# Recommendation model on one core: subtractions in smaller pieces, and one more tile's rows fetched by SyncE

**Profiler page.** The page is one execution under the profiler, slowest core; times in us unless marked ns, Lnnn a source line. Parts: engine busy times, 40 slices in busy tenths (PEclk is TensorE's granted clock), DMA queues, the critical chain, the costliest instruction groups (busy, mean ns, idle before and its releaser), DMA issues.

```text
span 561.6 us, 10915 instructions
## 1 busy us (share of the span) xinstructions
PE 520.1 (93%) x3192; PEld 442.0 (79%) x3192; DVE 265.7 (47%) x522; ACT 229.2 (41%) x504; POOL 395.9 (70%) x417
## 2 busy tenths in 40 slices
PE   1897689999999999999899989999899989999896
PEld 0785679888888889898787869897787869888775
DVE  2976854445453544354443534363443534353442
ACT  3455663424353535343442424343352425334241
POOL 6777877777777777777777777777777777777200
PEclk9999999999999999999999999999999999999999
DMA  7764643333333333333333333333333333333100
GB/s 177 201 182 89 196 75 62 54 54 55 56 57 54 54 57 57 52 54 56 54 54 54 54 54 55 53 53 55 54 54 53 55 54 52 52 54 54 20 1 1
DMA packets 19083, 36.94 MB, mean 66 GB/s; under 512 B 9250, under 2 KB 10274, under 8 KB 19043
## 3 DMA queue, kind: packets, MB, share of 16 engines
q0 software_dynamic: 13120, 26.90, 30.7%
q1 hardware_dynamic: 5826, 9.61, 5.9%
q10 hardware_dynamic: 96, 0.00, 0.0%
HBM read 36.46 MB, written 0.01 MB: 65 GB/s over the span
## 4 chain that ended last, share of the span: by engine, by line
POOL 41%; PE 36%; issue 14%; DMA 4%; ACT 2%; DVE 2%; SPq 1%; DVEq 0%; ACTq 0%
POOL ring L386 41%; PE banks L819 10%; PE banks L760 10%; PE banks L671 7%; DMA ring<-tables,rows 3%; PE turned L694 3%; PE banks L795 2%; PE banks L769 2%; PE banks L800 1%; DMA staged<-dense 1%; PE banks L735 1%; PE banks L778 1%; ACT z_rows L479 0%; SPq L328 0%; DVE h L607 0%
## 5 line engine op out<-in xcount | busy, mean ns | idle before, releaser
L386 POOL DMA_INDIRECT ring<-tables,rows x410 | 394.7, 963 | 126.6 <-issue 122.0
L819 PE MATMUL banks<-w_top,z 128*128 128x512 f32 x768 | 196.2, 402 | 3.0 <-DVE w_top L555 1.6
L819 PEld LDWEIGHTS banks<-w_top,z 128*128 128x128 f32 x768 | 139.0, 189 | 32.9 <-ACT z L482 5.3
L760 PEld LDWEIGHTS banks<-vecs 128*123 128x123 f32 x1024 | 114.2, 189 | 4.8 <-issue 3.8
L760 PE MATMUL banks<-vecs 128*123 128x104 f32 x1024 | 115.7, 271 | 2.1 <-ACT vecs L445 1.3
L416 ACT ACTIVATE vecs<-turned 128x512 f32<-128x512 f32 (+1 forms) x56 | 56.8, 1013 | 109.9 <-PE turned L694 109.7
L622 DVE COPY dots<-banks 32x208 f32<-32x208 f32 (+1 forms) x128 | 67.6, 528 | 70.9 <-PE banks L760 69.7
L463 ACT ACTIVATE dots<-banks 32x208 f32<-32x208 f32 x128 | 67.8, 530 | 71.7 <-PE banks L760 70.8
L561 DVE COPY vecs<-turned 128x512 f32<-128x512 f32 (+1 forms) x56 | 56.1, 1001 | 49.6 <-PE turned L694 49.3
L694 PE MATMUL turned<-ident,ring 128*128 128x128 f32 x410 | 63.0, 275 | 11.9 <-DMA ring<-tables,rows 11.8
L694 PEld LDWEIGHTS turned<-ident,ring 128*128 128x128 f32 x410 | 49.1, 142 | 22.9 <-issue 11.4
(11 more groups left out here) (62 smaller groups left out, 360.8 us busy)
## 6 DMA issues: line engine op xcount, KB each, us to landing
spare<-tables SPq DMA_DIRECT2D x768, 0.5 KB
ring<-tables,rows POOLq DMA_INDIRECT x410, 3.4
staged<-top_w SPq DMA_DIRECT2D x12, 512.0 KB, 4.3
staged<-dense SPq DMA_DIRECT2D x6, 128.0 KB, 2.6
staged<-bot_w SPq DMA_DIRECT2D x1, 512.0 KB, 6.4
b_rows<-top_b SPq DMA_DIRECT2D x1, 512.0 KB, 6.4
w_rows<-top_w SPq DMA_DIRECT2D x1, 512.0 KB, 7.4
staged<-bot_w SPq DMA_DIRECT2D x3, 64.0 KB
```

Of the source, the lines that this page charges most:

```text
L386: nc.gpsimd.indirect_dma_start(out=ring[:, f, :], out_offset=None, in_=table_rows, in_offset=bass.IndirectOffsetOnAxis(ap=rows[:, k, f:f + ...
L760: last = nc.tensor.matmul(dot_banks[n][0:DOT_ROWS, g // 4, g % 4 * P:g % 4 * P + 4 * TABLES], group.rearrange("p q f -> p (q f)")[:, 0:DOT ...
L819: last = nc.tensor.matmul(C[:, c, :], z0[:, zs, k, :], w_top1[:, ws, k, outputs(c)], start=at == 0, stop=at == len(products) - 1)
```

**Timings so far.**

- time, median of 3 runs: 564.19 us (563.85 to 566.04)
- the profiled execution: 563.4 us, span 561.6 us
- granted TensorE clock, mean: 0.993
- busy: PE, VectorE, ScalarE, GpSimd: 520.1, 265.7, 229.2, 395.9 us
- chain that ended last, by engine: POOL 41%, PE 36%, issue 14%, DMA 4%, ACT 2%, DVE 2%
- its largest line: POOL ring L386 41%
- gathers (L386): 410
- rows fetched by SyncE (L357): 768

**Reference program.**

```python
# DLRM, batch 2048, float32 throughout
x = relu(dense_x @ bot_w0.T + bot_b0)          # 13 -> 512
x = relu(x @ bot_w1.T + bot_b1)                # 512 -> 256
x = relu(x @ bot_w2.T + bot_b2)                # 256 -> 128
ly = vmap(lambda W, idx: W[idx])(emb_W, lS_i)  # 26 tables of 12500 x 128
T = concatenate([x[:, None, :], transpose(ly, (1, 0, 2))], axis=1)   # 27 x 128 for each sample
Zflat = einsum('bid,bjd->bij', T, T)[:, tril_i, tril_j]              # 351 pairs
z = relu(concatenate([x, Zflat], axis=1) @ top_w0.T + top_b0)        # 479 -> 1024
z = relu(z @ top_w1.T + top_b1)                # 1024 -> 1024
p = sigmoid(z @ top_w2.T + top_b2)             # 1024 -> 1
```

**Modification.** The low parts of the raw weights and of the second hidden layer are subtracted in pieces of 256 columns. SyncE also fetches the rows of table 25 for tile 3, so that GpSimd issues 25 gathers for that tile: the list of row numbers is made after load 8, read back after load 9, and 8 of the 128 rows are requested after each of loads 10 to 16, the other 72 after them. `weighed` keeps one half where it kept two.

```diff
-FIRST_BY_ROW = 5
+FIRST_BY_ROW = 3
 TILES_BY_ROW = (NT - FIRST_BY_ROW + 1) // 2
+BETWEEN = 8
+PIECE = 256
...
+            def fetch_rows(t, first, end):
+                place = (FIRST_BY_ROW // 2 + t) % 2
+                sp.load(numbers[0:end - first], row_list[0:1, t * P + first:t * P + end])
+                for p, number in zip(range(first, end), numbers):
+                    row = sp.snap(number, min_val=0, max_val=TABLES * ROWS - 1)
+                    sp.dma_start(spare[p:p + 1, place, :], table_rows[bass.ds(row, 1), :])\
+                      .then_inc(rows_by_sp[place], 16)
...
             for n, (kind, k, nrows, ncols) in enumerate(RAW):
                 if n >= SLOTS:
                     sp.wait_ge(low_made, n - SLOTS + 1)
...
                 if n == 8:
...
+                    sp.wait_ge(rows_step, 8)
+                    sp.dma_start(row_lists.rearrange("t p -> p t"), rows[:, FIRST_BY_ROW::2, BY_ROW],
+                                 allow_slow_non_contiguous=True).then_inc(lists_out, 16)
+                if n == 9:
+                    sp.wait_ge(lists_out, 16)
+                    sp.dma_start(row_list[:, :], row_lists.rearrange("(o t) p -> o (t p)", o=1)).then_inc(list_in, 16)
+                if n > 9:
+                    if n == 10:
+                        sp.wait_ge(list_in, 16)
+                    fetch_rows(0, fetched, fetched + BETWEEN)
+                    fetched += BETWEEN
             for t in range(TILES_BY_ROW):
                 if t >= 2:
                     sp.wait_ge(turns, (FIRST_BY_ROW + 2 * (t - 2)) * NU + NU)
-                for at in range(0, P, AT_ONCE):
...
+                for at in range(fetched if t == 0 else 0, P, AT_ONCE):
+                    fetch_rows(t, at, min(at + AT_ONCE, P))
...
-                nc.vector.tensor_tensor(low, slot, high.bitcast(F32), ALU.subtract).then_inc(low_made, 1)
+                for at in range(0, RAW[n][3], PIECE):
+                    some = slice(at, at + PIECE)
+                    last = nc.vector.tensor_tensor(low[:, some], slot[:, some], high[:, some].bitcast(F32), ALU.subtract)
+                last.then_inc(low_made, 1)
...
-                        nc.vector.tensor_tensor(h1[:, 1, :, :], relu[:, :, :], h1[:, 0, :, :].bitcast(F32),
-                                                ALU.subtract).then_inc(h1_low, 1)
+                        for m in range(M2):
+                            for at in range(0, ROUND, PIECE):
+                                some = slice(at, at + PIECE)
+                                last = nc.vector.tensor_tensor(h1[:, 1, m, some], relu[:, m, some],
+                                                               h1[:, 0, m, some].bitcast(F32), ALU.subtract)
+                        last.then_inc(h1_low, 1)
...
-                    pe.wait_ge(rows_by_sp[k.number // 2 % 2], k.both(16 * P, 16 * P))
+                    pe.wait_ge(rows_by_sp[k.number // 2 % 2],
+                               k.both(16 * P, 16 * P * ((k.number - FIRST_BY_ROW) // 4 + 1)))
```

More of the change, by code:

```diff
@@ L184, in dlrm @@
         wrapped = sb("wrapped", [P, TOP // 2], I32)
-        weighed = sb("weighed", [P, 2, TOP // 2], F32)
+        weighed = sb("weighed", [P, TOP // 2], F32)
         sums = sb("sums", [P, 2], F32)
@@ L197, in dlrm @@
         wrap = wrapped[:, :]
-        base = weighed[:, :, :].bitcast(I32).rearrange("p a n -> p (a n)")
+        base = weighed[:, :].bitcast(I32)
         turned = [ctx.enter_context(nc.psum_tensor(f"turned{n}", [P, 4, P], F32)) for n in range(2)]
@@ L319, in _ @@
         def _(sp):
+            numbers = [sp.alloc_register(f"row_number{n}") for n in range(AT_ONCE)]
+            def fetch_rows(t, first, end):
[5 more added lines that the diff above has]
+                      .then_inc(rows_by_sp[place], 16)
             for arrived, halves in ((first_idx_in, slice(0, HALVES)), (idx_in, slice(HALVES, TILES * HALVES))):
                 sp.dma_start(rows[:, halves, :], indices[:, halves, :]).then_inc(arrived, 16)
+            fetched = 0
             for n, (kind, k, nrows, ncols) in enumerate(RAW):
@@ L574, in weigh @@
                 nc.vector.scalar_tensor_tensor(
-                    weighed[:, c, :], C[:, c, :], 0.0, w2_rows[:, c, :],
+                    weighed[:, :], C[:, c, :], 0.0, w2_rows[:, c, :],
                     ALU.max, ALU.mult, accum_out=sums[:, c:c + 1]).then_inc(weighed_made, 1)
```

**Forecast.** The prediction took GpSimd's unbroken stream of gathers to bound the kernel: 564.2 us less 1.25 for one gather saved and 5.3 for shorter stalls gave 557.6 us, range 556.0 to 560.5.

**Effect.** The kernel now needs 1.3% less time.

The changed kernel takes 557.41 us (median of 4 runs, 556.98 to 558.69); the kernel before, run beside it, 564.02 us (562.32 to 566.04). The ratio is 0.9872, 95% interval 0.9846 to 0.9899. The profiled execution of the changed kernel is the slowest of its four, 558.69 us with a span of 556.9 us.

A forecast was written before the change was run, and what follows sets the result against it.

The forecast's parts named there:

- GpSimd sets the end, and a microsecond saved in the prologue is a microsecond at the end: Whole kernel: 410 gathers follow without a break from 3.8 us, so shortening GpSimd's stream anywhere shortens the kernel by as much.
- A gather needs once something that VectorE holds, and gets it between two instructions: Prologue and first phase: a 256-column piece holds a gather 0.4 us at most; about 5.3 of 7.3 us won.
- TensorE has the room: Buffers freed by 71.2 us are gathered into only at 81.4; weights up to 6 us later may hold TensorE 1 us.
- One gather saved is 1.25 us: GpSimd's stream: one gather fewer saves its pitch, 0.945 us plus a gap of 0.30, so 1.25 us.
- SyncE's rows come in time: Rows of tile 3: at 0.41 us a row, the 72 left are issued by about 115 us, needed near 150.
- Pieces held like one long subtraction: Rival, VectorE's back-to-back pieces: stalls grow to 9.5 us, kernel ends at 565 us; no own chance, within 0.5% got 0.10.
- The sum, 557.6 us: Whole kernel: 564.2 less 1.25 for one gather and 5.3 for shorter stalls gives 557.6 us.

**Why the prediction was right.**

**The main cause.** The kernel is faster because GpSimd's gathers no longer stand still behind VectorE's long subtractions. With the pieces as the only change the kernel took 558.25 us against 564.65, and the time that gathers took beyond 0.944 us each ("stalls" below) fell from 7.8 to 2.2 us; with the seventh tile fetched by SyncE as the only change it took 564.03 us, within the uncertainty of no change at all. The prediction gave the pieces 5.3 us; from the kernel before to the one with the pieces alone the stalls fell by 5.6 us. The gain arrives at TensorE as shorter waits for gathers. Here are these waits (us in total, times, longest us) in the kernel before, with the pieces alone, and with both changes:

```profile
PE turned L694 <- DMA ring<-tables,rows: 11.8, 15, 1.5
...
PE turned L702 <- DMA ring<-tables,rows: 6.1, 7, 1.5
...
PE turned L717 <- DMA ring<-tables,rows: 4.8, 5, 1.2
```

In the execution with both changes no more than 4.8 us of them are left, so the next microseconds saved on GpSimd alone need not reach the end.

**GpSimd sets the end, and a microsecond saved in the prologue is a microsecond at the end.** Right for the pieces. With them alone the last gather started 5.5 us sooner, which is the stalls saved, though all but 0.1 us of them lay in the first 85 us. It did not hold in the trace with the seventh tile alone: there the last gather started 2.06 us sooner, but the span was only 0.3 us shorter, as TensorE's work behind that gather took 1.6 us longer at a granted clock of 0.83 instead of 1.00.

**A gather needs once something that VectorE holds, and gets it between two instructions.** Right, and it was the step on which all hung. Gathers were held 0.24 us behind a piece of 256 columns and 0.51 us behind one of 512, to the end of that piece both times. What VectorE does matters as much as how long: in the kernel before, a fused operation of the same length that reads one of its inputs from PSUM holds nothing up, as its timeline shows.

```profile
31.69 1.23 DVE L597 SCALAR_TENSOR_TENSOR h<-banks,h 128x1024 fp32r<-128x1024 f32 x1 [0.81 <-ACT h L431]
32.24 0.94 POOL L386 DMA_INDIRECT ring<-tables,rows  x1 [0.30 <-issue]
```

The gather begins right inside it and takes its usual 0.94 us; four gathers began inside such operations in that trace, and none was held. The gather itself takes its row numbers from SBUF. The Trainium skill, in "SBUF — State Buffer", section "Who interferes with whom", says that a VectorE instruction with two SBUF inputs contends with a GpSimd instruction that reads SBUF, and in "SBUF: two separate sides" that the shared pair of ports is held exclusively for the whole instruction. For VectorE's instructions the traces agree on both: the subtraction, two inputs in SBUF, held the gather for up to 1.04 us, the operation on PSUM for nothing, and the hold ended with the single piece. For the gather they don't agree with the second. From the kernel before:

```profile
74.12 0.94 POOL L386 DMA_INDIRECT ring<-tables,rows  x1 [0.30 <-issue]
74.63 1.23 DVE L555 TENSOR_TENSOR w_top<-staged,w_top 128x1024 fp32r<-128x1024 f32 x1 [0.48 <-ACT w_top L410]
75.37 1.30 POOL L386 DMA_INDIRECT ring<-tables,rows  x1 [0.30 <-issue]
```

The subtraction began 0.51 us into the first gather and took its usual 1.23 us, so a gather does not keep VectorE out for its whole length; the second gather, begun inside the subtraction, ran 0.36 us over.

**TensorE has the room.** This step was too generous. The prediction saw 10 us between a turn (TensorE's transposes of a unit of gathered rows) and the gather into its buffers, let the last weights come up to 6 us later and TensorE be 1 us late. The last load of weights was issued at 78.9 us instead of 69.4. In the profiled execution of the changed kernel TensorE began the dots of tile 1 (the products of its pairs) at 97.3 us instead of 91.2 (6.1 us late) while the gathers came 5.5 us sooner, so the room was used up and 2.24 us were waited. Its granted clock was 0.64, 0.84, 0.83 and 0.85 in the four stretches of 10 us from 50 to 90 us, where before it had been 1.00, 0.97, 0.86 and 1.00, averages between the levels 1.2 and 2.4 GHz. Two of these stretches of the changed kernel, with the columns window, length, TensorE busy and matmuls, granted clock, DMA share, GB/s:

```profile
50.00:60.00 10.00, 5.80 (x22) 0.64 0.40 108
60.00:70.00 10.00, 8.20 (x60) 0.84 0.61 158
```

The clock fell after TensorE had stood from 50.7 to 53.8 us, waiting for the split of the second hidden layer: the next six matmuls took 2.91 us, against 1.64 before. With the first 48 matmuls of tile 0's dots, from 58 us on (7.83 us against 5.38) and 18 matmuls of the top layer from 86 us on (5.95 against 4.37), these three stretches account for 5.3 of the 6.1 us. But the kernel before stood as well, from 50.2 to 53.1 us, and kept its clock, so why it fell in one of them stays open.

With the pieces alone, at 1.00, 0.92, 0.91 and 1.00, the dots began at 92.8 us and no gather waited. So the late TensorE goes mostly with the low clock. How much the weights fetched later add isn't separated cleanly, since the kernel that fetched the rows of tile 3 only after the loads had another clock too (0.83, 0.99, 0.84, 1.00; dots at 93.7 us). But later weights alone don't use up the room: two more kernels fetched rows between the loads, one with whole subtractions (clock 0.68, 0.84, 0.80, 1.00; dots at 92.9 us) and one with pieces of 512 columns (0.83, 1.00, 0.83, 0.83; dots at 94.8 us), and in neither did a gather wait. The other three runs of the changed kernel were 1.2 to 1.7 us faster than the profiled one, which fits less waiting in them, but they have no trace.

**One gather saved is 1.25 us.** Not confirmed. Both changes together took 557.41 us and the pieces alone 558.25, each beside its own runs of the kernel before; by the ratios, 0.9872 and 0.9883, that is 0.6 us, well within the intervals. Alone, the seventh tile gave nothing that can be measured: a ratio of 0.9993, with an interval (0.9966 to 1.0019) that holds both nothing and 1.25 us.

**SyncE's rows come in time.** Right: the 72 rows of tile 3 that were left after the last load were issued by about 115 us, and they are used at 155.5. But the prediction took a row as 0.41 us and looked at tile 3 alone. Every 32 rows carry a register load of over 2 us besides, 62.7 us for a tile, against the 63.7 us in which GpSimd works through two. This is what makes the early start a part of the change that can't be left out: with the rows of tile 3 begun after the last load the kernel took 565.31 us, and TensorE waited four times, 8.6 us in all, for rows that SyncE had not fetched.

**Pieces held like one long subtraction.** This rival, with 565 us, fell: with the pieces alone, a gather that began in the middle of a run of four was held 0.23 us, and all stalls came to 2.2 us, not to 9.5.

The sum, 557.6 us, was met within 0.2 us. The interval of the measurement is 1.5 us to either side, so a match this close is in part luck, and errors may have cancelled in it: the one profiled execution lost 2.2 us to waits that the sum left out, and the seventh tile's 1.25 us, which it counted, was not seen alone.

**What to carry to other kernels.**

Where GpSimd's indirect DMAs set the pace, look at each gather that takes longer than its fellows and at what VectorE runs at that moment; if it is an operation with two inputs in SBUF, cut it into pieces, since a gather waits for the end of one instruction, and a piece costs only about 0.07 us (1.43 us for four against 1.23 for one). Before work is moved to a helper engine, work out that engine's whole stream at its own rate, set-up included, and not the first item's deadline alone: an engine that keeps pace with 1 us to spare in 64 needs its head start. Room between engines that was measured at full clock is smaller when the clock falls, and it shrinks from both ends when one of them gets faster.

**What the runs showed of the hardware.**

- A register load of numbers from SBUF on SyncE took 2.12 us for 32 of them (the median of 28), and a row of 512 bytes at an address from a register 0.41 us of SyncE's time, 0.49 us with all that goes with it.
- A gather that begins together with a subtraction isn't held. In the kernel before, one began at 62.49 us, as did a subtraction, and took 0.95 us; the subtraction took 1.26 us instead of 1.23. One that began 0.06 us after a subtraction was held for 1.04 us.
- The same kernel before ranged from 560.98 to 566.86 us over 23 runs, the one with the pieces alone from 557.88 to 558.50 over 4. Whether whole subtractions, each of which holds a gather from 0 to 1 us by chance, make this spread was not tested; they can't be all of it, since the kernel with pieces and the rows of tile 3 fetched after the loads ranged from 562.49 to 566.79 us over 10.
